# The order of work in the first group of layer 3's attention, taken from a table

## What was changed

Group 0 leaves the loop of its own and goes through the loop of the others, with a table of its own at the head of `TURNS3`. Each letter takes the next item of a stream: `q` the scores, weighted sums and round transposes, `f` fills and maxima, `e` projections. The early fills and the first transposed maxima stay ahead of it. The stream `f` of group 0 begins with its 14 late fills, then the maxima of chunk 1, then the fills of group 1; the stream `e` has two value projections and three query and key projections. So the list of instructions is the same and their order in group 0 is another.

```diff
--- before.py
+++ after.py
@@ -1274,6 +1274,7 @@
 
 
 TURNS3 = (
+    'ffefqqfqfqfqfqffqfqfqfqfqfeeffffeefqqqfqfqfqfqqfqfqqfqfqfqqfqfqqfqfqqfqfqqqfqqfqff',
     'qfeqqqqfqqfqqeeqeqqqfqqfeqfqfqqfqfffqqqfqfqqfqfqqfqfqqfefqqfqeeqqqfqf',
     'eeqqqqqfqqfeqqeqqqfqqfqfqqfqqfqfqqfqffqfqqfqfqeeqqqfqqfqqqfqqfefqfeff',
     'qqqfqqqfqfeqeqqqfqqqfefqqqqfqfqfffqqqfqfqqfqfqqfqfqqfqqfqqqfefqqf',
@@ -1341,76 +1342,27 @@
     behind = [name for name, _ in values(0, 1)]
     order = [name for name, _ in rotated(0, 0)] + [("rot", 1, 1)] + first[:2] + [name for name, _ in rotated(0, 1)] + [("first",)] + first[2:]
     order += [name for name, _ in values(0, 0)] + behind[:CT] + others[:1]
-    order += early + [("mt", 0, 0), behind[CT], others[1]] + [("s", *quads[0], z) for z in range(2)]
-    for G in range(1):
-        mine = [q for q in quads if q[0] == G]
-        b, g = divmod(G, GROUPS)
-        extra, begin = [], 0.0
-        if g == 0 and b > 0:
-            extra, begin = output(b - 1, range(CHUNKS)), 0.22
-        if g == 1 and b + 1 < B:
-            extra = rotated(b + 1, 0) + values(b + 1, 0) + rotated(b + 1, 1)
-        if g == 2 and b + 1 < B:
-            extra = heads(b + 1, 0) + values(b + 1, 1)
-        if g == 3 and b + 1 < B:
-            extra = heads(b + 1, 1)
-        if G == PHASES - 1:
-            extra, begin = output(B - 1, range(CHUNKS - 1)), 0.55
-            pieces = placed([(("we", i), 600) for i in range(WE_PIECES)] + [(("wg",), 600)], 0.0)
-            extra_pieces = [(0.05 + 0.45 * z, name) for z, name in pieces]
-        after = G * len(mine)
-        side = merged(fills(G + 1) if G + 1 < PHASES else [], extra, begin)
-        if G == PHASES - 1:
-            side = sorted(side + extra_pieces, key=lambda z: z[0])
-        weight = [4 * min(CHUNK, (c + 1) * CHUNK - j * P) / 1.2 + 400 for _, c, j in mine]
-        spent, put = 0.0, 0
-        if G == 0:
-            weight[:TPC] = [0.0] * TPC
-        for i, (_, c, j) in enumerate(mine):
-            u = after + i
-            if G == 0 and i < TPC:
-                n = 4 * i
-                order += [late[n]]
-                if i + 1 < TPC:
-                    order += [("s", *quads[u + 1], z) for z in range(2)]
-                order += late[n + 1:n + 2] + [("pv", *quads[u])] + late[n + 2:n + 3]
-                if i == 0:
-                    order.append(behind[CT + 1])
-                order += late[n + 3:n + 4]
-                if i + 1 == TPC:
-                    order += [("mf", 0, 0), ("mt", 0, 1), others[2], side[0][1], others[3]]
-                    order += [("s", *quads[u + 1], z) for z in range(2)]
-                    put = 1
-                    spent = 0.0
-                continue
-            if u + 1 < len(quads):
-                order += [("s", *quads[u + 1], z) for z in range(2)]
-            spent += weight[i] * 0.5
-            put = take_until(side, put, spent / sum(weight))
-            order.append(("pv", *quads[u]))
-            if G > 0 and i == 0:
-                order.append(("mt", G, 1))
-            if G > 0 and i == 1:
-                order.append(("rt", G - 1, 1))
-            if i == TPC + 1:
-                order.append(("rt", G, 0))
-            spent += weight[i] * 0.5
-            put = take_until(side, put, spent / sum(weight))
-    for G in range(1, PHASES):
+    order += early + [("mt", 0, 0)]
+    for G in range(PHASES):
         b, g = divmod(G, GROUPS)
         mine = [q for q in quads if q[0] == G]
-        q_items = []
+        q_items = [("s", *quads[0], z) for z in range(2)] if G == 0 else []
         for i, quad in enumerate(mine):
             if G * len(mine) + i + 1 < len(quads):
                 q_items += [("s", *quads[G * len(mine) + i + 1], z) for z in range(2)]
             q_items.append(("pv", *quad))
-            if i == 0:
+            if G > 0 and i == 0:
                 q_items.append(("mt", G, 1))
-            if i == 1:
+            if G > 0 and i == 1:
                 q_items.append(("rt", G - 1, 1))
             if i == TPC + 1:
                 q_items.append(("rt", G, 0))
         side = []
+        f_items = [name for name, _ in fills(G + 1)] if G + 1 < PHASES else []
+        e_items = []
+        if G == 0:
+            f_items = late + [("mf", 0, 0), ("mt", 0, 1)] + f_items
+            e_items = [behind[CT], others[1], behind[CT + 1], *others[2:]]
         if g == 0 and b > 0:
             side = output(b - 1, range(CHUNKS))
         if g == 1 and b + 1 < B:
@@ -1422,9 +1374,9 @@
         if G == PHASES - 1:
             side = output(B - 1, range(CHUNKS - 1))
         pieces = [("we", i) for i in range(WE_PIECES)] + [("wg",)] if G == PHASES - 1 else []
-        streams = {"q": iter(q_items), "f": iter([name for name, _ in fills(G + 1)] if G + 1 < PHASES else []),
-                   "e": iter([name for name, _ in side]), "w": iter(pieces)}
-        for turn in TURNS3[G - 1]:
+        streams = {"q": iter(q_items), "f": iter(f_items),
+                   "e": iter(e_items + [name for name, _ in side]), "w": iter(pieces)}
+        for turn in TURNS3[G]:
             order.append(next(streams[turn]))
     return order + [("rt", PHASES - 1, 1)] + [name for name, _ in output(B - 1, range(CHUNKS - 1, CHUNKS))]
```

## The program it belongs to

```python
q_in = _apply_rope(xh, sin, cos).reshape(B, S, E)
k_in, v_in = q_in, x
q = (q_in @ Wq.T + bq).reshape(B, S, H, D)      # H = 16, D = 16
k = (k_in @ Wk.T + bk).reshape(B, S, H, D)
v = (v_in @ Wv.T + bv).reshape(B, S, H, D)
scores = jnp.einsum('bqhd,bkhd->bhqk', q, k) * scale
scores = jnp.where(causal[None, None], scores, -jnp.inf)
attn = jax.nn.softmax(scores, axis=-1)
ctx = jnp.einsum('bhqk,bkhd->bqhd', attn, v).reshape(B, S, E)
attn_out = ctx @ out_proj_w.T + out_proj_b
x1 = _layer_norm(x + attn_out, ln1_w, ln1_b)
```

## Baseline

| | us |
|---|---|
| time before, median of 3 (2135.75 to 2139.31) | 2136.89 |
| profiled execution, its own time | 2137.78 |
| profiled execution, span | 2136.0 |
| TensorE busy | 1955.2 (92%) |
| VectorE busy | 1439.6 (67%) |
| ScalarE busy | 1187.2 (56%) |
| mean granted TensorE clock | 0.942 |

### One profiled run, no edit

The page is one execution under the profiler, slowest core; times in us unless marked ns, Lnnn a source line. Parts: engine busy times, 40 slices in busy tenths (PEclk is TensorE's granted clock), DMA queues, the critical chain, the costliest instruction groups (busy, mean ns, idle before and its releaser), DMA issues. The chain is left out here.

```text
span 2136.0 us, 36371 instructions
## 1 busy us (share of the span) xinstructions
PE 1955.2 (92%) x13222; PEld 1465.4 (69%) x13222; DVE 1439.6 (67%) x3130; ACT 1187.2 (56%) x2135; POOL 350.3 (16%) x445
## 2 busy tenths in 40 slices
PE   7999978999999999999995799999999999869996
PEld 6788847889888888888884345555554454446775
DVE  4677646767676777767664567687787677447886
ACT  2444437868686777768651346566566555613322
POOL 1222201000000000000002111040140020114554
PEclk9999989999999999999997669999999989879998
DMA  4311020000000000000021421232321323111110
GB/s 153 98 53 48 21 83 11 11 1 21 1 21 11 11 21 1 11 1 11 1 62 42 80 52 23 41 50 61 52 45 41 57 51 77 41 59 35 60 40 25
DMA packets 69694, 84.47 MB, mean 40 GB/s; under 512 B 15416, under 2 KB 60304, under 8 KB 69264
## 3 DMA queue, kind: packets, MB, share of 16 engines
q1 hardware_dynamic: 68064, 81.22, 15.5%
q10 hardware_dynamic: 1456, 0.93, 0.2%
HBM read 39.91 MB, written 16.78 MB: 27 GB/s over the span
## 5 line engine op out<-in xcount | busy, mean ns | idle before, releaser
L2025 DVE TENSOR_REDUCE soft_mx<-soft_bank 128x1 f32<-128x512 f32 (+3 forms) x640 | 378.2, 633 | 143.5 <-PE soft_bank L1722 96.7
L1903 ACT ACTIVATE soft_pT<-soft_psS 128x1024 f32<-128x1024 f32 (+3 forms) x384 | 295.2, 808 | 155.8 <-PE soft_psS L1753 107.0
L1139 DVE TENSOR_TENSOR attn_pT<-attn_ring,attn_pT 128x512 fp32r<-128x512 f32 (+1 forms) x320 | 218.8, 684 | 134.5 <-ACT attn_pT L1060 134.4
L1060 ACT ACTIVATE attn_pT<-attn_ring 128x512 fp32r<-128x512 f32 (+1 forms) x320 | 194.2, 607 | 136.4 <-PE attn_ring L1008 69.0
L1117 DVE TENSOR_REDUCE attn_nmax<-attn_psS 128x1 f32<-128x616 f32 x256 | 203.8, 797 | 55.2 <-PE attn_psS L83 53.5
L1712 PE MATMUL soft_bank<-keep_ks,soft_qs 48*128 48x512 f32 (+3 forms) x768 | 165.4, 450 | 50.4 <-DVE soft_mx L2025 40.8
L1050 ACT ACTIVATE soon_prob<-soon_prob,attn_rinv 128x616 f32<-128x616 f32 x256 | 203.7, 831 | 0.0
L1041 ACT ACTIVATE soon_prob<-attn_psS,attn_nmax 128x616 f32<-128x616 f32 x256 | 200.3, 787 | 5.5 <-DVE attn_nmax L1117 5.0
L1712 PEld LDWEIGHTS soft_bank<-keep_ks,soft_qs 48*128 48x128 f32 x768 | 77.1, 201 | 176.9 <-DVE soft_mx L2025 132.0
L1008 PE MATMUL attn_ring<-share_ident,soon_prob 128*128 128x128 f32 (+1 forms) x1280 | 191.2, 272 | 1.0 <-DVE attn_pT L1139 0.6
L1767 PE MATMUL soft_psO<-soft_pT,soon_prob 128*32 128x512 f32 (+3 forms) x1536 | 178.7, 540 | 0.0
(11 more groups left out here) (333 smaller groups left out, 4234.9 us busy)
## 6 DMA issues: line engine op xcount, KB each, us to landing
soft_qs<-pass_qk SPq DMA_DIRECT2D x180, 64.0 KB, 2.3
keep_ks<-pass_qk SPq DMA_DIRECT2D x180, 64.0 KB, 2.4
x_layer<-attn_xn SPq DMA_DIRECT2D x12, 512.0 KB, 2.9
fold_x_all<-in_x SPq DMA_DIRECT2D x4, 1024.0 KB, 13.3
keep_xT<-in_xT SPq DMA_DIRECT2D x4, 1024.0 KB, 7.6
out<-moe_acc SPq DMA_DIRECT2D x16, 256.0 KB, 2.1
share_xs<-x_layer SPq DMA_DIRECT2D x3, 1024.0 KB, 5.9
share_xs<-x_layer SPq DMA_DIRECT2D x6, 512.0 KB, 3.8
```

Source lines behind the costliest of these rows:

```text
L1060: nc.scalar.activation(pT[0][0:rows, g % PT_RING, :], ring[at["p", u, j] % RING][0:rows, :], ACT.Copy).then_inc(p_hi, 1)
L1139: nc.vector.tensor_tensor(pT[1][0:rows, g % PT_RING, :], ring[at["p", u, j] % RING][0:rows, :], pT[0][0:rows, g % PT_RING, :].bitcast(F32) ...
L1903: nc.scalar.activation(pT[:, (2 * u + z) % 4, :, 0:wd], psS[z][:, :, 0:wd], ACT.Exp, scale=SCALE3).then_inc(exp_done, 1)
L2025: nc.vector.tensor_reduce(heads, bank[at[name] % RING3][:, 0:len(zs) * wd].rearrange("p (z w) -> p z w", w=wd), X, ALU.max).then_inc(dve_r ...
```

## Forecast, written ahead of the run

The prediction took TensorE, at half clock and with gaps, to bound the first group. It summed 5 us from waits and 4.5 from the clock, less about 0.5 for the first scores, to 9 us: 2128 us, range 2115 to 2139.

## Timing with the edit

Run time went down by 1.2%.

| | before | after |
|---|---|---|
| median, us | 2138.1 (2135.75 to 2140.42) | 2114.82 (2104.73 to 2118.02) |
| profiled execution, its time, us | 2137.78 | 2118.02 |
| profiled execution, span, us | 2136.0 | 2116.2 |
| TensorE busy, us | 1955.2 | 1939.6 |
| mean granted TensorE clock | 0.942 | 0.951 |

The ratio is 0.9883, 95% interval 0.9847 to 0.9919: 23 us faster by the medians of four executions each (the table of the kernel before, ahead of the change, has three of its four). A second set of executions of the same two kernels gave 0.9892 (0.9869 to 0.9914). One execution of the kernel before, which took 6555.15 us where its other ones took 2126 to 2141, is left out of every figure of this document.

The account below looks back on a forecast made before the run.

Parts of the forecast that it names:

- TensorE sets the pace, with gaps and at half clock: First group, 1180 to 1260 us: TensorE limits, busy 66 of 80 us, at granted clocks of 0.67, 0.67, 0.50 and 0.50.
- Five us gained, all from shorter waits of the fills: First group: fills of maxima wait 14.4 us for banks; some 4 us stay, 5 of the other 10 go.
- The clock's term: First group: with fewer gaps the clock rises 10 to 15 us earlier than near 1260, saving 4 to 5 us.
- The first scores come half a us later: Start of the first group: the first scores now stand behind three fills, costing about 0.5 us.
- The strongest way to the other side: No earlier rise, later groups lose 5 us in another half-clock stretch, waits win nothing: 2142 us; slower overall given 0.09.

## Review

### Why the prediction had the direction right and the size wrong

The prediction was 2128 us, in a range of 2115 to 2139; 2114.82 us were measured, 23 us below the kernel before where 9 were forecast.

**The main cause.** In the second chunk of group 0 TensorE's clock no longer falls to half for 48 us. Of the 21.3 us between the means of all executions the clock as a whole is some 15, and the second chunk's new order alone brought 11 of them (a mean clock of 0.9507 for 0.9439). Before, the clock was at full speed from 1206 to 1213 us. In these 7 us stood a wait of 0.91 us for a projection's bank and then, at the opening of the chunk, two of 1.03 and 0.90 us for exponentials. From 1213 to 1261 it was at 0.50. After, it was 1.00 through the whole chunk, whose stage took 23.0 us and not 43.3. Two experiments put the place to the test. Moving two fills into that opening, alone and in the old order, brought the kernel from 2134.4 to 2120.8 us on average, at a clock higher by 0.0077. Moving two fills out of the opening in the new order cost 8 us; the clock fell between 1208 and 1209, beside waits of 0.52 and 0.90 us, and stayed down for 24 us.

What is shown is that the order at this place decides how long the clock is lost. That the two waits for exponentials are what makes it fall is likely and not shown. With the two moved fills these waits were 0.61 and 0.29 us, and in the one trace taken the clock still fell, but was back within 4 us.

**TensorE sets the pace, with gaps and at half clock: right.** Of the 25.8 us that the stages of the two chunks lost, 19.2 were TensorE's busy time for nearly the same matmuls and 6.6 its idle time.

**Five us gained, all from shorter waits of the fills: near in the sum, and by luck.** At equal clock the changed kernel is 6.3 us below the one before, but the fills gave only part of it. In the trace their waits went from 9.9 to 6.9 us, 3.0 and not 5, and there were 14 of them as before. The rest came from waits that the prediction did not name: 2.8 us for exponentials, 0.8 for the combined maxima and 0.6 for a projection's bank. These rounded sums make 7.2 us, where TensorE's idle time fell by 6.6.

**The clock's term: wrong, 15 us and not 4.5.** This is the step that failed. The prediction read the clock in stretches of 20 us and let it rise 10 to 15 us ahead of 1260. From 1200 to 1220 that reading gives 0.67, the mean of a rise and a fall; in steps of a few us the same trace shows 0.98 from 1206 to 1213. The question was not how much earlier the clock would come back, but whether it would be lost at 1213; then 48 us at half speed were at stake.

The Trainium skill, in "TensorE: Matmul & The Clock Gate", Terms, puts the penalty of time spent throttled at about that time by (1 - K/N), where K/N is the share of clock pulses let through, 4/8 at half rate. For 48 us that makes an estimate of 24 us. The trace has less: TensorE's busy time in the second stage fell by 16.9 us, and over all executions the clock's share is 15 us. The Trainium skill tells on the same page, under "HAM oscillation", of a kernel whose waits for DMA throttle TensorE at every tile. The trace agrees in that waits stood ahead of the fall; here they were of about 1 us each and mostly for exponentials, and one fall lasted 48 us.

**The first scores come half a us later: right.** From the transposed maxima to the first scores it was 6.00 us before (1169.75 to 1175.75) and 6.45 after (1174.15 to 1180.60).

**What the halves of the change do.** With the second chunk's new order alone the kernel took 2118.8 us on average, with the first chunk's alone 2132.7, with both 2113.1. So 15.6 of the 21.3 us come with the second chunk alone. The first chunk's order is worth under 2 us by itself and 5.7 us in front of the new second chunk. In the traces the clock is then at full speed by 1201 us, and with the old first chunk only at 1214 (0.66 from 1200 to 1220).

**The strongest way to the other side** was that the clock would not rise earlier and would be lost once more behind the group, for some 10 us. A fall did come after the second chunk (0.55 from 1234 to 1241 us), but the kernel before was at half clock until 1261.

**What stays open.** Two redundant fills added at the same opening left the median at 2138.83 us, though two of the ten executions took 2121.38 and 2123.83 at a clock of 0.95. Why fills that are moved there keep the time at half clock short in most executions, and fills that are added do not, was not settled.

### What to carry to other kernels

Read the granted clock in steps of one or two us around every change of level, not in slices of 20: look at the waits ahead of each fall. Here waits of about 1 us stood ahead of 48 us at half speed, and another order at this place was worth 11 to 12 us of clock. Put work that does not depend on the slow partner (here fills) between pairs of matmuls that wait for it, first at the places where a stage opens, and measure it, as fills added there did not help. Then split what a reorder brought by the mean clock of many executions; a single trace can be the exception of its kernel, as the one of the kernel with the two added fills was: 2121.38 us where the median was 2138.83.

### What the runs showed that was not expected

- One list of instructions has times 20 us apart that go with the clock: with the two added fills, 2121.38 us at a mean clock of 0.952 and 2143.26 us at 0.940.
- A us at half speed costs this kernel less than half a us. A mean clock lower by 0.01 is 2136 x 0.01 / 0.5 = 43 us more at half speed, and goes with 16 us: an estimate of 0.37 us for each.
- Once lost, the clock stayed at half for 48 us although TensorE was busy for 43.28 of them; with two fills moved out of the chunk's opening in the new order it came back after 24 us, 21.49 of them busy. Steady work alone did not bring it back at once: in the latter case TensorE was busy for 17.98 of the last 18 us at half speed. What decides the difference was not found.
